# Cross attention: the row sums of a head pair made in step 1 of the next pair instead of step 0, and turned, inverted and applied one place later each

## The chip, the cores and the metric

The kernel runs on one core of a Trainium2 chip. The metric is the device time of one execution in microseconds; the kernel before took 3098.9 us (median of 3 runs, 3097.12 to 3105.09). Five engines work side by side, each through its own list of instructions in order: TensorE (PE: matmuls, PEld: its weight loads), VectorE (DVE), ScalarE (ACT), GpSimd (POOL) and SyncE (SP, which issues DMAs). They wait for one another by semaphores alone.

## What is computed

A decoder layer on x (8 x 512 x 256): self attention, cross attention to a context (8 x 1024 x 256), and a mixture of experts, each followed by a residual and a layer norm. The change lies in cross attention alone:

```python
lat, ctx = layer_norm(latents), layer_norm(context)
q = (lat @ Wq)          # 16 heads of 64, 512 queries
k, v = split(ctx @ Wkv) # 1024 keys
k = apply_rope(k, cos, sin)
attn = clip(einsum('bhnd,bhsd->bhns', q, k) * scale, -11, 11)
attn = softmax(attn)
out = einsum('bhns,bhsd->bhnd', attn, v)
return out @ Wo + bo
```

## The kernel before

Three stages run one after the other, each with its own block of engine programs: self attention, cross attention (in the profile from about 640 to 2490 us), experts. Matmuls are made of three products of split operands (suffixes h and l: high part and the rest), so each float32 result keeps its accuracy.

Cross attention loops over `ALL` = 64 head pairs, n = 8 b + m: eight batches b of eight pairs m = 0 to 7. A pair has four steps j, a step two units a; a unit is 128 of the 1024 keys times 512 queries of both heads (128 x 1024 numbers). For each unit:

- TensorE makes the scores (L892) in the two banks of slot A or B,
- ScalarE takes their exponential into SBUF (L1057), in one of five places that are reused in turn,
- GpSimd clips it to [exp(-11), exp(11)] (L864),
- TensorE multiplies it with V (`values`, L907) into the pair's o bank, and VectorE adds it up in `acc` (`added`, L1208 and L1211).

Once a pair is over, the sum over keys is missing. `sums` (L916) multiplies `acc` with ones into a side bank. On VectorE `sum_turned` transposes it in 32 x 32 blocks (L1170), which frees the side bank, and inverts one column of each block (L1172); `inverse` turns that back into a full tile (L1175); `o_scaled` (L1180) multiplies the o bank with it, which frees the o bank; ScalarE's `o_hi` (L1049) and VectorE's `o_lo` (L1184) split the result.

The rest of the work is laid between these steps as side jobs (L922, L969), each with one of two side banks, 6 and 7, taken strictly in turn: `lump(n, j)` lists them for the steps j = 0 and 2. In step 0: the second half of the keys of pair n + 1, and its queries; in step 2: the first half of the keys of pair n + 2. In addition, at m = 0 and 4 V jobs in both steps (in step 2: two, ahead of the keys), at m = 3 and 7 four V jobs in step 2 behind the keys, at m = 1 and 5 (from the second group on) a `y` job, the output projection, in step 2, at m = 5 and 6 the transposes `cx` and `lx` of the next batch's rows (L969). The sums take a side bank too, between the two lumps. A job waits until the job two places ahead of it in this order has been read out of the bank. The order is fixed by the list `order`, which the class `Slots` turns into semaphore counts. Keys are read by VectorE in `k_parts` (L1149 and L1150; the second frees the bank), then swapped across partitions by four DMAs, and joined in `k_turned` (L1155); ScalarE's `k_hi` (L1034) and GpSimd's `k_lo` (L846) split them.

TensorE's own order in a step is: scores of the next step, side jobs, values of this step, and, in step 0, the sums of the pair before. VectorE's order is written by hand: at each (j, a) the add, and then what the branches name.

Of the kernel before, what the change touches and what calls it, by code (L numbers as in the profile page):

```python
# [579 lines left out]
def cross_attention(nc, x1_dram, context, cos, sin, lg, lb, cg, cb, bo, x2_dram, ident, raw, loaded):  # L580
# [7 lines left out]
    ALL, GROUPS = S * PAIRS, S * 2  # L588
# [4 lines left out]
    with ExitStack() as ctx:  # L593
# [90 lines left out]
        order = [(key, 4 + n % 4) for n, key in enumerate(first)]  # L684
        order += [(("s", 0, 0, a), "AB"[a]) for a in range(2)]
        side = 0
        for n in range(ALL):
            for j in range(4):
                after = (n, j + 1) if j < 3 else (n + 1, 0)
                if after[0] < ALL:  # L690
                    order += [(("s", *after, a), "AB"[a]) for a in range(2)]
                if j % 2 == 0:
                    for key in lump(n, j):
                        order.append((key, 6 + side % 2))
                        side += 1
                if j == 0:
                    order.append((("o", n), 4 + n % 2))
                    if n:
                        order.append((("sum", n - 1), 6 + side % 2))
                        side += 1  # L700
        order += [(("sum", ALL - 1), 6), (("y", GROUPS - 1, 0), 7), (("y", GROUPS - 1, 1), 5)]
        slots = Slots(order, {}, ("o",))
        filled = {s: sem(f"b_filled{s}") for s in banks}
# [40 lines left out]
        def wait_drained(eng, key):  # L744
            eng.wait_ge(drained[slots.slot(key)], slots.drained(key, 0))

        def bank(key, a=0):
            return ps[:, banks[slots.slot(key)] + a, :]
# [5 lines left out]
        def fill(key, ins):  # L754
            ins.then_inc(filled[slots.slot(key)], 1)
# [14 lines left out]
        with nc.Block() as block:  # L770
# [140 lines left out]
            def sums(pe, n):  # L911
                key = ("sum", n)
                wait_free(pe, key)
                pe.wait_ge(acc_ready, unit(n, 3, 1) + 1)
                for hh in range(2):
                    mm = pe.matmul(bank(key)[hh * HD:(hh + 1) * HD, :], ones[:, :], acc[:, n % 2, hh, :],  # L916
                                   start=True, stop=True)
                fill(key, mm)
# [53 lines left out]
            @block.tensor  # L972
            def _(pe):
                for n in range(4):
                    key = ("tab", n)
                    if n == 0:
                        pe.wait_ge(table_in, 16 * 8)
                    for t in range(4):
                        mm = pe.transpose(bank(key)[:, t * P:(t + 1) * P],
                                          table[:, n // 2, 4 * (n % 2) + t, :, :].rearrange("p r n -> p (r n)"), ident[:, :])  # L980
                    fill(key, mm)
                for key in first[4:]:
                    if key[0] in ("k", "v", "q"):
                        pe.wait_ge(weights.lo_done, {"k": 1, "v": 2, "q": 3}[key[0]])
                    job(pe, key)
                scores(pe, 0, 0)
                for n in range(ALL):
                    for j in range(4):
                        if j < 3:
                            scores(pe, n, j + 1)  # L990
                        elif n + 1 < ALL:
                            scores(pe, n + 1, 0)
                        if j % 2 == 0:
                            for key in lump(n, j):
                                job(pe, key)
                        values(pe, n, j)
                        if j == 0 and n:
                            sums(pe, n - 1)
                sums(pe, ALL - 1)
                for a in range(2):  # L1000
                    job(pe, ("y", GROUPS - 1, a))
# [110 lines left out]
            def _(dve):  # L1112
# [39 lines left out]
                def k_turned(n, half):  # L1152
                    dve.wait_ge(swapped, 64 * (2 * n + half + 1))
                    wait_drained(dve, ("k", n, half))
                    dve.tensor_tensor(turned[:, half, :], turned[:, half, :], swap_to[:, :], ALU.add).then_inc(rotated, 1)  # L1155
# [18 lines left out]
                def inverse(n):  # L1174
                    link(dve.transpose(r[:, :].rearrange("p (n c) -> p n c", c=32),  # L1175
                                       rc[:, :].unsqueeze(2).broadcast_to([P, B // 32, 32])))

                def o_scaled(n):
                    dve.wait_ge(ot_ready, n)
                    drain(("o", n), dve.tensor_tensor(o[:, :], bank(("o", n)), r[:, :], ALU.mult))  # L1180

                def o_lo(n):
                    dve.wait_ge(oh_ready, n + 1)
                    dve.tensor_tensor(OT[1][:, n % PG, :], o[:, :], OT[0][:, n % PG, :].bitcast(F32), ALU.subtract  # L1184
                                      ).then_inc(ot_ready, 1)
# [51 lines left out]
                for n in range(ALL):  # L1237
                    b, m = divmod(n, PAIRS)
                    g, p = divmod(n, PG)
                    more, next_b = n + 1 < ALL, b + 1 < S  # L1240
                    for j in range(4):
                        for a in range(2):
                            at = (j, a)
                            added(n, j, a)
                            if at == (0, 0) and p == 2 and g:
                                projected(g - 1, 0)
                            if at == (0, 1) and more:
                                k_parts(n + 1, 1)
                            if at == (1, 1):
                                if p == 2 and g:  # L1250
                                    projected(g - 1, 1)
                                if more:
                                    q_lo(n + 1)
                            if at == (2, 0):
                                if more:
                                    k_turned(n + 1, 1)
                                if n >= 2:
                                    o_lo(n - 2)
                                if n:
                                    sum_turned(n - 1)  # L1260
                            if at == (2, 1):
                                if n:
                                    inverse(n - 1)
                                if n + 2 < ALL:
                                    k_parts(n + 2, 0)
                            if at == (3, 0) and n:
                                o_scaled(n - 1)
                            if at == (3, 1) and n + 2 < ALL:
                                k_turned(n + 2, 0)
                            if next_b:  # L1270
                                if m < 3 and at in ((0, 0), (1, 0)):
                                    if (m, j) == (0, 0):
                                        dve.wait_ge(ctx_in, 16 * (b + 2))
                                        dve.wait_ge(lat_in, 16 * (b + 2))
                                    for t in (4 * m + 2 * j, 4 * m + 2 * j + 1):
                                        ins = row_sums(t, rows[:, t, :])
                                    if (m, j) == (2, 1):
                                        link(ins)
                                if m == 2 and at == (3, 1):
                                    variances(0, ROWS, rows_var)  # L1280
                                if m == 3 and at == (3, 0):
                                    shifted(rows_rstd, 3 * b + 4, 0, ROWS, rows_shift)
                                if m == PAIRS - 2 and at in ((0, 0), (1, 0), (2, 1), (3, 0)):
                                    z_lo(("cx", b + 1, ((0, 0), (1, 0), (2, 1), (3, 0)).index(at)))
                                if m == PAIRS - 1 and at == (0, 0):
                                    z_lo(("lx", b + 1, 0))
                                    z_lo(("lx", b + 1, 1))
                            if b:
                                if m == 2 and at == (2, 1):
                                    out_sums(2 * b - 1)  # L1290
                                if m == 2 and at == (3, 0):
                                    variances(ROWS, ROWS + NT, out_var)
                                if m == 3 and at == (1, 0):
                                    shifted(out_rstd, b, ROWS, ROWS + NT, out_shift)
# [805 lines left out]
```

## Time and profile before

| | before |
|---|---|
| median of 3 runs | 3098.9 us (3097.12 to 3105.09) |
| profiled execution | 3100.41 us, its span 3098.7 |
| busy: TensorE, VectorE, GpSimd, ScalarE | 2758.8, 2066.4, 1562.7, 1317.2 us (89, 67, 50, 43% of the span) |
| cross attention, 640 to 2490 us | TensorE 1619.55 of 1850 us busy, VectorE 1307.32, GpSimd 1019.09, ScalarE 840.86 |
| mean granted clock of TensorE | 0.96 in the whole, 0.95 between 640 and 2490 us |

Busy time is what instructions took, summed by engine. The granted clock is the share of full speed that TensorE was given; it has two levels, and a mean between them says how much of a stretch lay on each. In a timeline each row is an instruction or a few of one kind merged; square brackets give the idle time of the engine ahead of it and what ended it.

### The profile page before, as it was taken

What the parts mean: (1) busy time and instruction counts of PE and PEld (TensorE: products, weight loads), DVE (VectorE), ACT (ScalarE), POOL (GpSimd) and SP (SyncE); (2) the same over time, 40 slices, a digit from 0 to 9 for tenths busy, and PEclk for the clock granted to TensorE, in tenths of its full rate; (3) what the DMA queues carried; (4) which work ended last, traced back from release to release, by engine and by line L of the source; (5) the groups of instructions that cost most, each with busy time, mean ns of one, the idle gap of its engine ahead of it and who ended that gap; (6) DMA issues with size and microseconds to landing.
All of it is one profiled execution on the core that took longest, in us unless ns stands there. A gap on an engine that the chain in (4) does not pass through costs nothing. (4 is left out here: it accounts for less than half of the span.)

```text
span 3098.7 us, 46399 instructions
## 1 busy us (share of the span) xinstructions
PE 2758.8 (89%) x17196; PEld 1934.8 (62%) x17244; DVE 2066.4 (67%) x3174; ACT 1317.2 (43%) x1869; POOL 1562.7 (50%) x1091
## 2 busy tenths in 40 slices
PE   8999999959888888889888889889889969999996
PEld 6888888844444544545545545545545449899995
DVE  4555555558668668668668668677667764588786
ACT  2223222234444544544544544544544432465554
POOL 3222222217546546546546556556555615588775
PEclk9999999979999999999999999999999989999998
DMA  9100000030010110110110110110100124488776
GB/s 259 21 15 15 16 15 15 15 83 22 18 38 21 33 36 24 32 35 24 31 37 22 31 38 21 31 38 21 31 18 21 31 82 150 137 235 224 215 220 181
DMA packets 163497, 197.63 MB, mean 64 GB/s; under 512 B 28353, under 2 KB 117185, under 8 KB 163265
## 3 DMA queue, kind: packets, MB, share of 16 engines
q1 hardware_dynamic: 138960, 165.39, 17.9%
q0 software_dynamic: 14304, 18.75, 3.6%
q10 hardware_dynamic: 10000, 10.38, 1.4%
q8 instruction: 146, 2.39, 0.3%
q14 instruction: 87, 0.70, 0.1%
HBM read 115.00 MB, written 45.90 MB: 52 GB/s over the span
## 5 line engine op out<-in xcount | busy, mean ns | idle before, releaser
L864 POOL TENSOR_SCALAR raw<-raw 128x1024 f32<-128x1024 f32 x410 | 549.1, 1339 | 613.0 <-ACT raw L1057 587.8
L1057 ACT ACTIVATE raw<-b_ps 128x1024 f32<-128x1024 f32 x410 | 407.0, 1022 | 465.0 <-PE b_ps L892 462.9
L1211 DVE TENSOR_TENSOR b_acc<-b_acc,raw 128x1024 f32<-128x1024 f32 x308 | 398.5, 1294 | 136.0 <-POOL raw L864 130.5
L907 PE MATMUL b_ps<-raw 128*64 128x512 f32 x1640 | 418.0, 620 | 3.1 <-POOL raw L864 3.1
L1704 PE MATMUL c_ps<-c_xT_l,c_w_h 128*128 128x256 f32 x1504 | 306.3, 287 | 6.3 <-DVEq L1946 3.8
L846 POOL TENSOR_TENSOR b_KT_l<-b_turned,b_KT_h 128x512 fp32r<-128x512 f32 x128 | 234.4, 1832 | 37.5 <-ACT b_KT_h L1034 27.4
L1704 PEld LDWEIGHTS c_ps<-c_xT_l,c_w_h 128*128 128x128 f32 x1504 | 244.6, 193 | 10.9 <-DVEq L1946 6.1
L892 PEld LDWEIGHTS b_ps<-b_QH,b_KT_h 64*128 64x128 f32 x1024 | 97.0, 186 | 224.9 <-issue 211.7
L273 POOL TENSOR_TENSOR a_Pe<-a_Sc,a_same 128x2048 f32<-128x2048 f32 x32 | 117.8, 3680 | 234.4 <-DVE a_Sc L518 161.2
L892 PE MATMUL b_ps<-b_QH,b_KT_h 64*128 64x512 f32 x1024 | 231.5, 448 | 0.5 <-ACT raw L1057 0.5
L907 PEld LDWEIGHTS b_ps<-raw 128*64 128x64 f32 x1640 | 101.1, 139 | 198.9 <-issue 185.0
L864 POOL TENSOR_SCALAR b_fifth<-b_fifth 128x1024 f32<-128x1024 f32 x102 | 140.4, 1377 | 157.8 <-ACT b_fifth L1057 151.5
L1155 DVE TENSOR_TENSOR b_turned<-b_turned,b_swap_to 128x512 f32<-128x512 f32 x128 | 177.5, 1387 | 61.6 <-DMA b_swap_to<-b_swap_from 61.6
L922 PE MATMUL b_ps<-b_wv_h,b_cT_h 128*128 128x512 f32 x256 | 118.8, 464 | 97.8 <-DVE b_swap_from L1150 56.3
L892 PE MATMUL b_ps<-b_QL,b_KT_h 64*128 64x512 f32 x1024 | 204.4, 395 | 0.0
L892 PE MATMUL b_ps<-b_QH,b_KT_l 64*128 64x512 f32 x1024 | 203.5, 393 | 0.0
L1583 POOL TENSOR_TENSOR c_w_l<-c_raw,c_w_h 128x1024 fp32r<-128x1024 f32 x82 | 167.4, 2063 | 59.4 <-ACT c_w_h L1755 59.4
L502 DVE TENSOR_REDUCE a_Sc<-a_ps 128x32 f32<-128x512 f32 x128 | 80.9, 684 | 149.8 <-PE a_ps L331 149.8
L1704 PE MATMUL c_ps<-c_xT_l,c_w_l 128*128 128x256 f32 x624 | 176.7, 283 | 0.0
L1011 ACT ACTIVATE raw<-b_ps 128x512 f32<-128x512 f32 x128 | 76.6, 598 | 216.2 <-PE b_ps L922 216.2
L1208 DVE TENSOR_TENSOR b_acc<-raw 128x1024 f32<-128x1024 f32 x38 | 74.1, 1950 | 135.2 <-POOL raw L864 135.2
L1605 POOL DMA_INDIRECT c_ys<-c_yr,c_goal_u x78 | 131.3, 1683 | 62.2 <-DMA c_ys<-c_yr,c_goal_u 46.8
(261 smaller groups left out, 7112.5 us busy)
## 6 DMA issues: line engine op xcount, KB each, us to landing
c_raw<-in_L_ffn_W_dram SPq DMA_DIRECT2D x117, 512.0 KB, 5.8
b_swap_to<-b_swap_from SPq DMA_DIRECT2D x512, 64.0 KB, 2.0
xs<-zeros ACTq DMA_DIRECT2D x1, 10140.0 KB, 58.3
c_xg<-xs SPq DMA_DIRECT2D x39, 260.0 KB, 7.1
b_rows<-in_ctx_dram SPq DMA_DIRECT2D x8, 1024.0 KB, 5.7
a_xt<-in_x_dram SPq DMA_DIRECT2D x72, 64.0 KB, 2.1
x<-a_x1t SPq DMA_DIRECT2D x64, 64.0 KB, 1.9
b_rows<-x SPq DMA_DIRECT2D x8, 512.0 KB, 6.6
```

Source lines behind the costliest of these rows:

```text
L273: pool.tensor_tensor(Pe[:, :, :].rearrange("p h (t b) -> p (h t) b", b=BI), Sc[:, t % 2].rearrange("p h t -> p (h t)").unsqueeze(2).broadc ...
L846: pool.tensor_tensor(KT[1][:, n % 2, cols], turned[:, half, :], KT[0][:, n % 2, cols].bitcast(F32), ALU.subtract).then_inc(k_ready, 1)
L864: pool.tensor_scalar(place(u), place(u), HI, LO, ALU.min, ALU.max).then_inc(clipped, 1)
L892: mm = pe.matmul(bank(key, hh), keys[own, n % 2, t * P:(t + 1) * P], query[own, n % 2, :], start=(i == 0), stop=(i == len(terms) - 1))
L907: mm = pe.matmul(bank(key)[hh * HD:(hh + 1) * HD, :], V[:, t, (2 * p + hh) * HD:(2 * p + hh + 1) * HD], place(u)[:, hh * B:(hh + 1) * B], ...
L922: mm = pe.matmul(dst, lhsT, rhs, start=(a == 0), stop=(a == len(terms) - 1))
L1057: drain(key, act.activation(place(u), both(key), ACT.Exp, scale=SCALE))
L1155: dve.tensor_tensor(turned[:, half, :], turned[:, half, :], swap_to[:, :], ALU.add).then_inc(rotated, 1)
L1211: dve.tensor_tensor(total, total, place(u), ALU.add).then_inc(acc_ready, 1)
L1583: pool.tensor_tensor(WS[m][n % 2][1][:, cols], raw[:, n % 2, m, cols], WS[m][n % 2][0][:, cols].bitcast(F32), ALU.subtract).then_inc(w_rea ...
L1605: pool.indirect_dma_start(out=ys[:, :], out_offset=bass.IndirectOffsetOnAxis(ap=goal_u[:, j % 4, t:t + 1], axis=0), in_=yr[:, j % 2, t, :] ...
L1704: mm = pe.matmul(ps[:, 2 * s + m, (hb % 2) * T:(hb % 2 + 1) * T], lhsT, rhs, start=(a == 0), stop=(a == 3 * KD - 1))
```

## The change

In step 0 of pair n the sums of pair n - 1 no longer follow the values; they follow the values of step 1. Their side bank is the same: between the lump of step 0 and that of step 2 nothing else asks for one. On VectorE the turning and inverting of the sums moves from place (2, 0) to (2, 1), where it stands behind that place's add and ahead of `k_parts`; `inverse` moves from (2, 1) to (3, 0), `o_scaled` from (3, 0) to (3, 1), ahead of `k_turned`.

```diff
                 if j == 0:
                     order.append((("o", n), 4 + n % 2))
-                    if n:
-                        order.append((("sum", n - 1), 6 + side % 2))
-                        side += 1
+                if j == 1 and n:
+                    order.append((("sum", n - 1), 6 + side % 2))
+                    side += 1
...
                         values(pe, n, j)
-                        if j == 0 and n:
+                        if j == 1 and n:
                             sums(pe, n - 1)
...
                                 if n >= 2:
                                     o_lo(n - 2)
+                            if at == (2, 1):
                                 if n:
                                     sum_turned(n - 1)
-                            if at == (2, 1):
-                                if n:
-                                    inverse(n - 1)
                                 if n + 2 < ALL:
                                     k_parts(n + 2, 0)
                             if at == (3, 0) and n:
-                                o_scaled(n - 1)
-                            if at == (3, 1) and n + 2 < ALL:
-                                k_turned(n + 2, 0)
+                                inverse(n - 1)
+                            if at == (3, 1):
+                                if n:
+                                    o_scaled(n - 1)
+                                if n + 2 < ALL:
+                                    k_turned(n + 2, 0)
```

VectorE before, in steps 2 and 3 of a pair (b_r is the tile of the turned sums, b_swap_from what the keys' bank is read into, b_OT_l the result of `o_lo`):

```order
L1211 TENSOR_TENSOR b_acc<-b_acc,raw 128x1024
L1155 TENSOR_TENSOR b_turned<-b_turned,b_swap_to 128x512
L1184 TENSOR_TENSOR b_OT_l<-b_o,b_OT_h 128x512
L1170 STREAM_TRANSPOSE b_r<-b_ps 128x512
L1172 RECIPROCAL b_rc<-b_r 128x16
L1211 TENSOR_TENSOR b_acc<-b_acc,raw 128x1024
L1175 STREAM_TRANSPOSE b_r<-b_rc 128x512
L1149 TENSOR_TENSOR b_turned<-b_ps,b_cosT 128x512
L1150 TENSOR_TENSOR b_swap_from<-b_ps,b_sinT 128x512
L1211 TENSOR_TENSOR b_acc<-b_acc,raw 128x1024
L1180 TENSOR_TENSOR b_o<-b_ps,b_r 128x512
```

VectorE in the changed kernel, the same place of the same pair:

```order
L1211 TENSOR_TENSOR b_acc<-b_acc,raw 128x1024
L1155 TENSOR_TENSOR b_turned<-b_turned,b_swap_to 128x512
L1184 TENSOR_TENSOR b_OT_l<-b_o,b_OT_h 128x512
L1211 TENSOR_TENSOR b_acc<-b_acc,raw 128x1024
L1170 STREAM_TRANSPOSE b_r<-b_ps 128x512
L1172 RECIPROCAL b_rc<-b_r 128x16
L1149 TENSOR_TENSOR b_turned<-b_ps,b_cosT 128x512
L1150 TENSOR_TENSOR b_swap_from<-b_ps,b_sinT 128x512
L1211 TENSOR_TENSOR b_acc<-b_acc,raw 128x1024
L1175 STREAM_TRANSPOSE b_r<-b_rc 128x512
L1211 TENSOR_TENSOR b_acc<-b_acc,raw 128x1024
L1180 TENSOR_TENSOR b_o<-b_ps,b_r 128x512
```

The add of unit (2, 1) now stands ahead of L1170, which frees the sums' bank, and L1175 no longer ahead of L1149 and L1150, which free the keys' bank.

TensorE before, from the values of step 0 to the scores of step 3 in a pair m = 0:

```order
L907 MATMUL b_ps<-raw 64x512 x4
L916 MATMUL b_ps<-b_acc,b_ones 64x512 x2
L892 MATMUL b_ps<-b_QH,b_KT_h 128x512 x2
L892 MATMUL b_ps<-b_QL,b_KT_h 128x512 x2
L892 MATMUL b_ps<-b_QH,b_KT_l 128x512 x2
L892 MATMUL b_ps<-b_QH,b_KT_h 128x512 x2
L892 MATMUL b_ps<-b_QL,b_KT_h 128x512 x2
L892 MATMUL b_ps<-b_QH,b_KT_l 128x512 x2
L907 MATMUL b_ps<-raw 64x512 x4
L892 MATMUL b_ps<-b_QH,b_KT_h 128x512 x2
```

TensorE in the changed kernel, the same stretch:

```order
L907 MATMUL b_ps<-raw 64x512 x4
L892 MATMUL b_ps<-b_QH,b_KT_h 128x512 x2
L892 MATMUL b_ps<-b_QL,b_KT_h 128x512 x2
L892 MATMUL b_ps<-b_QH,b_KT_l 128x512 x2
L892 MATMUL b_ps<-b_QH,b_KT_h 128x512 x2
L892 MATMUL b_ps<-b_QL,b_KT_h 128x512 x2
L892 MATMUL b_ps<-b_QH,b_KT_l 128x512 x2
L907 MATMUL b_ps<-raw 64x512 x4
L916 MATMUL b_ps<-b_acc,b_ones 64x512 x2
L892 MATMUL b_ps<-b_QH,b_KT_h 128x512 x2
```

The sums (L916) moved behind six groups of scores and the values of step 1; everything from the scores of step 3 on is as it was.

## Rows read from the trace of the kernel before

**Rows 1.** waits of TensorE's matmuls in the whole span: total us, times, longest us

```profile
PE b_ps L969 <- DVE b_swap_from L1150: 57.6, 21, 3.4
PE b_ps L922 <- DVE b_swap_from L1150: 56.3, 31, 5.0
PE b_ps L922 <- DVE b_r L1170: 49.6, 35, 1.5
...
PE b_ps L969 <- DVE b_r L1170: 19.3, 14, 1.5
PE b_ps L916 <- DVE b_swap_from L1150: 17.7, 9, 2.4
```

**Rows 2.** timeline, TensorE, pair 0: start us, duration us, engine, line, operation, tiles, shapes

```profile
1149.80 1.03 PE L916 MATMUL b_ps<-b_acc,b_ones 128*64 128x512 f32 x4
1150.76 0.50 PE L892 MATMUL b_ps<-b_QH,b_KT_h 64*128 64x512 f32 x2
...
1154.21 0.51 PE L892 MATMUL b_ps<-b_QH,b_KT_h 64*128 64x512 f32 x2
...
1158.99 0.50 PE L922 MATMUL b_ps<-b_wv_h,b_cT_h 128*128 128x512 f32 x1 [1.51 <-DVE b_r L1170]
```

**Rows 3.** timeline, GpSimd, the same pair

```profile
1152.87 1.04 POOL L864 TENSOR_SCALAR raw<-raw 128x1024 f32<-128x1024 f32 x1 [8.17 <-ACT raw L1057]
1153.99 2.33 POOL L846 TENSOR_TENSOR b_KT_l<-b_turned,b_KT_h 128x512 fp32r<-128x512 f32 x1
1156.40 1.36 POOL L864 TENSOR_SCALAR raw<-raw 128x1024 f32<-128x1024 f32 x1
1157.85 1.36 POOL L864 TENSOR_SCALAR b_fifth<-b_fifth 128x1024 f32<-128x1024 f32 x1
1159.28 2.10 POOL L864 TENSOR_SCALAR raw<-raw 128x1024 f32<-128x1024 f32 x1
```

**Rows 4.** timeline, VectorE, the same pair

```profile
1153.94 1.22 DVE L1211 TENSOR_TENSOR b_acc<-b_acc,raw 128x1024 f32<-128x1024 f32 x1 [4.48 <-POOL raw L864]
1155.09 1.78 DVE L1155 TENSOR_TENSOR b_turned<-b_turned,b_swap_to 128x512 f32<-128x512 f32 x1
1156.79 1.52 DVE L1184 TENSOR_TENSOR b_OT_l<-b_o,b_OT_h 128x512 fp32r<-128x512 f32 x1
1158.23 0.70 DVE L1170 STREAM_TRANSPOSE b_r<-b_ps 128x512 f32<-128x512 f32 x1
1158.97 0.25 DVE L1172 RECIPROCAL b_rc<-b_r 128x16 f32<-128x16 f32 x1
1159.26 1.22 DVE L1211 TENSOR_TENSOR b_acc<-b_acc,raw 128x1024 f32<-128x1024 f32 x1
1160.40 0.70 DVE L1175 STREAM_TRANSPOSE b_r<-b_rc 128x512 f32<-128x512 f32 x1
```

**Rows 5.** timeline, TensorE, pair 7

```profile
1355.63 0.51 PE L922 MATMUL b_ps<-b_wv_h,b_cT_h 128*128 128x512 f32 x1 [1.52 <-DVE b_r L1170]
...
1359.12 0.50 PE L922 MATMUL b_ps<-b_wv_h,b_cT_h 128*128 128x512 f32 x1 [1.83 <-DVE b_swap_from L1150]
```

**Rows 6.** timeline, TensorE, pair 6

```profile
1331.28 1.11 PE L969 MATMUL b_ps<-ident,b_rows 128*128 128x128 f32 x4 [2.84 <-DVE b_swap_from L1150]
```

**Rows 7.** timeline, VectorE, pair 5

```profile
1291.87 1.79 DVE L1211 TENSOR_TENSOR b_acc<-b_acc,raw 128x1024 f32<-128x1024 f32 x1
```

**Rows 8.** timeline, TensorE, pair 3

```profile
1222.77 1.08 PE L916 MATMUL b_ps<-b_acc,b_ones 128*64 128x512 f32 x4 [2.36 <-DVE b_swap_from L1150]
...
1231.18 0.50 PE L922 MATMUL b_ps<-b_wv_h,b_cT_h 128*128 128x512 f32 x1 [0.70 <-DVE b_r L1170]
```

**Rows 9.** windows of 7 us: busy us by engine (times), granted clock, DMA

```profile
1222.80:1229.80 7.00, 7.00 (x40) 3.59 (x41) 6.52 (x6) 3.51 (x5) 6.42 (x5) 1.00 0.15 37
1452.30:1459.30 7.00, 7.00 (x33) 3.30 (x35) 6.01 (x6) 2.08 (x3) 5.91 (x5) 0.76 0.16 40
```

**Rows 10.** one line's instructions, L1211: ns min/median/max, first and last start

```profile
L1211 DVE TENSOR_TENSOR b_acc<-b_acc,raw x308: 1199/1224/2300, 694.3 to 2487.0; 128x1024 f32<-128x1024 f32 x154
```

## The prediction

> **What bounds the kernel now.** I read the page first: TensorE is busy 89% of the span, VectorE 67%, GpSimd 50%, ScalarE 43%; the chain that ended last lies almost wholly in the expert stage, which the change does not touch, so it says nothing here. Then the waits of TensorE's matmuls, longest first [rows 1]. In cross attention nearly all its lost time has two causes on VectorE: L1150, the second instruction of k_parts (57.6, 56.3 and 17.7 us), and L1170, the transpose that empties a bank of sums (49.6 and 19.3 us in 49 waits, none over 1.5). It practically never waits for ScalarE or GpSimd. So a change here is worth what it does to those waits, plus what the clock makes of them. The reader should then look at one place in order of time, on three engines. I take pair 0 of the third batch (pairs are counted 0 to 7 within each of 8 batches; every batch repeats the pattern).
>
> TensorE [rows 2]: the sums of the last pair at 1149.80, scores of step 2 from 1150.76, then the values of step 1, scores of step 3 from 1154.21, then side jobs, the second of which starts only at 1158.99, 1.51 us late, because its bank is the one the sums used. GpSimd [rows 3] idles 8.17 us until the step-2 scores have been exponentiated, then runs five instructions back to back. VectorE [rows 4] idles 4.48 us until GpSimd's first clip, and then it is the late one: add at 1153.94, k_turned, o_lo, and only at 1158.23 the transpose.
>
> **The change part by part.** It adds and removes no instruction and no DMA, and the side banks are filled in the same order as before; only places move.
>
> 1. TensorE issues the sums after the values of step 1 instead of step 0. The step-2 scores then begin at 1149.80 and not 1150.76, 0.96 us earlier; step 3 begins when it did. GpSimd waited for nothing but those scores, and VectorE for GpSimd, so both chains of [rows 3, 4] start 0.96 us earlier. This is a gain hidden in the change.
>
> 2. On VectorE the add of unit (2,1) now stands ahead of the transpose. What does it cost there? Start to start it took 1.14 us at 1159.26. But there it had just got ahead of GpSimd: the clip that started 0.02 us later took 2.10 instead of 1.04. Where GpSimd is already at work, the instruction of VectorE is the one that stretches: k_turned took 1.78 and o_lo 1.52 beside GpSimd's 2.33 and 1.36, though they have half the elements of the add that took 1.22. Moved up, the add would be issued right at the end of o_lo (1158.23 in old time), while GpSimd's clip of 1157.85 runs to 1159.21. I let it wait for that and then work 1.08: 2.05 us start to start. The bounds are 1.14 (no waiting) and 2.3, the longest add of all [rows 10]. I take 2.05, since the clip and the add move together by the same 0.96 and so meet as the rows stand.
>
> The Trainium skill, in GPSIMD Engine Reference, section Specifications, says that GpSimd's way into SBUF is shared with VectorE and that instructions of VectorE with two SBUF inputs contend. By that rule the add waits, and the transpose out of PSUM (0.70 at 1158.23, with a clip running beside it) does not: the trace agrees with both.
>
> 3. So the sums' bank is released 2.05 - 0.96 = 1.09 us later than now. Places where this is the last wait: the v job of pair 0 (7 batches) and of pair 4 (8), the y job of pair 1 (7) and, in the last batch, of pair 5 (1): 23 places, 25 us. Their stall grows from 1.5 to 2.6 us.
>
> 4. inverse leaves the stretch ahead of k_parts (0.73 us start to start). k_parts ends earlier by 0.96 + 0.73 + 1.14 - 2.05 = 0.78 us. Where a job waits for it behind one that waits for the sums, the second wait decides. Pair 7 [rows 5]: the two stalls are 1.52 and 1.83; the first job starts 1.09 later, the second can start at most 1.83 - 1.09 = 0.74 earlier: 7 x -0.74 = -5 us. Pair 6 [rows 6], stall 2.84: 7 x -0.78 = -5.5 us. Pair 5 [rows 7] has bias instructions on GpSimd between its clips and VectorE's add took 1.79 already; GpSimd there can't start 0.96 earlier, since an add of VectorE holds it, I reckon only 0.2, and the moved add must wait for its clip: 7 x +0.2 = +1 us (bounds -0.8 and +1). Pair 3 [rows 8]: the 2.36 us stall of the sums goes, since they come after 3.5 us of other matmuls; but VectorE and GpSimd are both late there with layer-norm work, k_parts ends where it did, and the gained time is waited for in front of the first v job (about 5.5 us instead of 0.7). 8 x -0.3 = -2 us (bounds -1 and +1 each).
> Sum of stalls: 25 - 5 - 5.5 + 1 - 2 = +13.5, say +13 us.
>
> 5. o_scaled and k_turned one place later: hidden. Between the last clips of a pair, which o_scaled's add waits for, and the values that need its bank, TensorE issues values, a step of scores (with values 3.45 us from start to start in [rows 2]) and side jobs; o_scaled itself is short, and k_turned now stands farther from its swap, so its waits for the DMA shrink on an engine that isn't the bound. The cover is thinnest in pair 2, where VectorE has layer-norm sums as well; if it failed there, 0.7 us (o_scaled, by the equally large transpose of [rows 4]) in 8 pairs, 5 us in all.
>
> 6. The clock. After the 1.51 us stall the granted clock stays 1.00; after stalls of 2.37 us, six alike in pair 3, it fell three times (mean 0.76 in the 7 us behind the one at 1452.23, 1.00 behind the one at 1222.77) [rows 9]: the lower level is 1.2 GHz, the other 2.4. In the 0.76 stretch 33 matmuls are recorded where the other has 40, which is 7/40 x 7 = 1.2 us lost; by the clock (1 - 0.76) x 7 = 1.7. I take 1.5 us for a fall. The 23 stalls of step 3 grow to 2.6 us: with a little more than the half seen at 2.37 I expect 14 of them to fall, against none now. Some go: pair 6's two stalls shrink from 4.4 to 3.6 in all, and the three after pair 3's sums vanish, though its long stall makes others: -2. 12 x 1.5 = 18 us. Bounds: 0 (none) and 23 x 1.7 = 39.
>
> The Trainium skill, in TensorE: Matmul & The Clock Gate, section Terms, counts the penalty of throttled time as that time x (1 - K/N), thus half of it: 1.7 us for the fall above, and the sum would be 33 us and not 31.
>
> Sum: +13 + 18 = +31 us. The profiled execution took 3100.41 us (span 3098.7 and 1.7 around it), 1.5 above the median 3098.9 of three runs that lie from 3097.1 to 3105.1. 3100.4 + 31 = 3131; beside the median, 3130 us.
>
> **The rivals.**
> A, faster. The moved add doesn't wait for GpSimd and costs 1.14 as at 1159.26. Its place is VectorE between o_lo and the transpose; it decides wherever GpSimd's clip (3,0) has ended before o_lo, or starts after the add. Then the sums are late by only 0.18 (23 places, +4 us), and k_parts comes 1.69 earlier: pair 7 7 x -1.65, pair 6 7 x -1.69, pair 5 7 x -0.8, pair 3 8 x -0.8, with the +4 together -31 us; with four falls fewer (-6) it ends at -37: 3063, beside the median 3062. For it: the median add takes 1.22 [rows 10]. Against it: that is the length beside an idle GpSimd or just ahead of it; right at the end of o_lo GpSimd has work in a row until 1161.38 [rows 3]. The turning point is a moved add of about 1.6 us.
> B, almost no change. The stalls grow as worked out, but the added falls are as many as those that go: 3100.4 + 13 = 3113, beside the median 3112. For it: three of six at 2.37 stayed at 1.00. Against it: the other three.
> C, heavier. All 23 stalls fall, at 1.7 us each, and pair 6 gives back its two: 13 + 39 - 3 = +49: 3149. For it: the step from 1.5 (none falls) to 2.37 (half do) is steep, and 2.6 is farther on. Against it: three of six at 2.37.
> That nothing moves is excluded: the order of instructions changes in all 63 pairs.
>
> **How the numbers follow.** Forecast 0.60 (own range 3115 to 3145), A 0.12, B 0.18, C 0.10. A difference of 0.3%, 9 us, is what a measurement of this kernel can tell. Faster: A, 0.12. Within 0.3% (3090 to 3108): the lower part of B and what lies between A and B, 0.13. Slower 0.75. The range 3098 to 3150 leaves out A and what lies beyond C, some 0.2, and takes in B.
>
> **What would show it.** Right: the matmuls' waits for L1170 grow from 69 to about 100 us or more in total, with single ones of 2.6, while those for L1150 shrink; the add ahead of L1170 is recorded with some 2.1 us and not 1.2; VectorE's idle time before the step-2 add is 3.5 us in pair 0 and not 4.48; the granted clock between 640 and 2490 us is under the present 0.95; L916 is not waited for any more in pair 3. Wrong: an add of 1.2 us ahead of L1170 (then A), a granted clock as before (then B), or a new wait of L907 for L1180 (o_scaled late, step 5). What would upset the whole sum is TensorE waiting for clips.

## The result: 41 us slower

| | before | changed |
|---|---|---|
| median of 4 runs | 3099.95 us (3097.12 to 3105.09) | 3140.62 us (3130.48 to 3147.04) |
| ratio, 95% interval | | 1.0126 (1.0096 to 1.0157) |
| profiled execution, its span | 3100.41, 3098.7 us | 3141.8, 3140.1 us |
| mean granted clock | 0.959 | 0.946 |
| busy: TensorE, VectorE, GpSimd, ScalarE | 2758.8, 2066.4, 1562.7, 1317.2 us | 2789.6, 2085.2, 1567.6, 1317.9 us |

The median before is of the three runs named above and a fourth, 3101.01 us. The spans differ by 41.4 us. From the first to the last matmul of cross attention, called the loop below, it is 1848.1 us before and 1887.8 after: 39.7 of the 41.4 lie in the stage that was changed.

The waits of TensorE's matmuls in the changed kernel, which answer to [rows 1] (total us, times, longest us):

```profile
PE b_ps L922 <- DVE b_r L1170: 123.8, 38, 5.2
PE b_ps L969 <- DVE b_r L1170: 42.5, 14, 3.5
PE b_ps L969 <- DVE b_swap_from L1150: 24.4, 21, 2.0
...
PE b_ps L922 <- DVE b_swap_from L1150: 20.1, 16, 5.3
...
PE b_ps L907 <- DVE b_o L1180: 4.8, 8, 1.1
```

For the transpose that frees the sums' bank it is 166.3 us and not 68.9, for k_parts 44.5 and not 131.6 (L916 no longer waits at all for it), and 4.8 us are new, the values that wait for o_scaled. Together 215.6 against 200.5: 15 us more. That is less than half of the loss.

The same pair as in [rows 2 to 4], in the changed kernel. VectorE, then GpSimd, then the row of TensorE at which the wait ends (start us, duration us, engine, line, operation, tiles, shapes, idle time ahead and what ended it):

```profile
1153.31 1.23 DVE L1211 TENSOR_TENSOR b_acc<-b_acc,raw 128x1024 f32<-128x1024 f32 x1 [3.62 <-POOL raw L864]
1154.45 1.79 DVE L1155 TENSOR_TENSOR b_turned<-b_turned,b_swap_to 128x512 f32<-128x512 f32 x1
1156.16 1.52 DVE L1184 TENSOR_TENSOR b_OT_l<-b_o,b_OT_h 128x512 fp32r<-128x512 f32 x1
1157.61 2.05 DVE L1211 TENSOR_TENSOR b_acc<-b_acc,raw 128x1024 f32<-128x1024 f32 x1
1159.59 0.70 DVE L1170 STREAM_TRANSPOSE b_r<-b_ps 128x512 f32<-128x512 f32 x1
...
1152.24 1.04 POOL L864 TENSOR_SCALAR raw<-raw 128x1024 f32<-128x1024 f32 x1 [7.33 <-ACT raw L1057]
...
1157.22 1.36 POOL L864 TENSOR_SCALAR b_fifth<-b_fifth 128x1024 f32<-128x1024 f32 x1
...
1160.34 0.50 PE L922 MATMUL b_ps<-b_wv_h,b_cT_h 128*128 128x512 f32 x1 [2.65 <-DVE b_r L1170]
```

Three things are to be read here. VectorE waits 3.62 us for the first clip instead of 4.48: the early scores did bring the chains forward, by 0.86. The add ahead of the transpose starts while the clip of 1157.22 runs until 1158.58, and takes 2.05 us instead of 1.22; it does so in 47 of 63 pairs. And the v job waits 2.65 us instead of 1.51.

The add's length goes with who is ahead in every kernel here. Of the 384 adds of this form in the loop of the changed kernel 64 take 1.8 us or more, and in all 64 an instruction of GpSimd had begun before the add and ran beside it; before there are 21.

A lone stall is called here one of the 23 places of step 3 of the prediction, where a job waits for the sums' bank and the next one waits for nothing. Behind them the granted clock, which answers to [rows 9]; it is 1.00 behind all 23 before (busy us by engine with the number of instructions, granted clock, DMA share, GB/s):

```profile
1160.40:1167.40 7.00, 7.00 (x26) 4.16 (x28) 2.64 (x5) 0.60 (x1) 0.16 (x1) 0.76 0.01 2
1187.40:1194.40 7.00, 7.00 (x38) 5.08 (x40) 6.65 (x11) 0.00 (x0) 0.19 (x1) 0.76 0.16 40
```

What the lower level does to matmuls is seen in the first of them. Those of one form start 0.24 us apart ahead of the fall and 0.42 behind it:

```profile
1161.15 0.40 PE L922 MATMUL b_ps<-b_wv_h,b_cT_h 128*128 128x512 f32 x1
1161.39 0.47 PE L922 MATMUL b_ps<-b_wv_l,b_cT_h 128*128 128x512 f32 x1
...
1162.51 0.63 PE L922 MATMUL b_ps<-b_cT_l,b_wk_h 128*128 128x512 f32 x1
1162.93 0.63 PE L922 MATMUL b_ps<-b_cT_h,b_wk_l 128*128 128x512 f32 x1
```

Of the 23 lone stalls 18 are followed by a fall now. Counted over the loop, TensorE was at the lower level for 178 us (36 stretches) before and for 250 us (56 stretches) after. The 39.7 us fall into two parts: TensorE is idle 14.7 us longer in the loop, and its 8272 matmuls there, the same number in both kernels, are recorded as busy for 25.0 us longer. These 25.0 us go with the 71 us more at the lower level: 0.35 us for each.

### The profile page after: what moved, and what is told of

It is laid out like the page before. It is cut to its first block and busy times, and to the rows that moved or that the text cites. A ratio compares the mean times of both kernels' runs of the same rounds, so it can differ in the third digit from the quotient of the medians.

```text
span 3140.1 us, 46461 instructions
## 1 busy us (share of the span) xinstructions
PE 2789.6 (89%) x17244; PEld 1963.3 (63%) x17244; DVE 2085.2 (66%) x3174; ACT 1317.9 (42%) x1869; POOL 1567.6 (50%) x1091
## 5 line engine op out<-in xcount | busy, mean ns | idle before, releaser
L1211 DVE TENSOR_TENSOR b_acc<-b_acc,raw 128x1024 f32<-128x1024 f32 x308 | 427.2, 1387 | 113.3 <-POOL raw L864 108.2
L846 POOL TENSOR_TENSOR b_KT_l<-b_turned,b_KT_h 128x512 fp32r<-128x512 f32 x128 | 237.3, 1854 | 37.3 <-ACT b_KT_h L1034 27.2
L1155 DVE TENSOR_TENSOR b_turned<-b_turned,b_swap_to 128x512 f32<-128x512 f32 x128 | 159.1, 1243 | 28.1 <-DMA b_swap_to<-b_swap_from 28.0
```

Source lines behind the costliest of these rows:

```text
L846: pool.tensor_tensor(KT[1][:, n % 2, cols], turned[:, half, :], KT[0][:, n % 2, cols].bitcast(F32), ALU.subtract).then_inc(k_ready, 1)
L1211: dve.tensor_tensor(total, total, place(u), ALU.add).then_inc(acc_ready, 1)
```

## Experiments

Each kernel was timed in rounds against the kernel before on the same chip; the ratio is to that one.

### TensorE's half alone

```diff
-                        if j == 0 and n:
+                        if j == 1 and n:
                             sums(pe, n - 1)
```

(with the place of the sums in `order`; VectorE as before)

> TensorE's half of the change alone: the sums behind the values of step 1, VectorE's order as before. My account (T: the loss is the add moved ahead of the transpose, the sums' later place on TensorE is a gain): both chains start 0.96 us earlier, so each of the 23 lone stalls of 1.5 us shrinks to about 0.6, pair 7 and pair 6 gain 0.96 each: stalls -22 -14 = about -36 us, some falls of the clock less, in all 3045 to 3065 us. Rival R1 (the later sums are what costs, since the transpose then waits for them): not faster than 3100, and VectorE's transpose waits for L916.

3047.5 us, ratio 0.984 (0.981 to 0.987): faster than before by 51 us, within what was expected. The waits for L1170 fell to 54 us, those of pairs 0 and 4 from 1.51 to 0.67:

```profile
PE b_ps L922 <- DVE b_r L1170: 42.5, 38, 3.0
...
PE b_ps L969 <- DVE b_r L1170: 11.9, 14, 1.0
```

So the sums' later place on TensorE was a gain, and the loss of the whole change is on VectorE.

### VectorE's half alone

The changed kernel with `order` and `sums` as before.

> VectorE's half alone: the sums on TensorE behind the values of step 0 as before, turning, inverting and applying one place later. T: the sums' bank is released by the full cost of the add later, without the 0.96 us given back: lone stalls of 3.4 to 3.6 us instead of 1.5, 23 x 2.05 = +47 us of stalls, less what k_parts gains without the shift (pair 7 and 6: about +0.2 each), and all of them bring the clock down: 3165 to 3190 us, slower than the whole change (3141). Rival R1: faster than the whole change, at most 3120.

3177.9 us, ratio 1.0267 (1.0231 to 1.0302), as expected. Its lone stalls are 3.48 to 3.5 us (3.37 the last one), and 177.4 us go to L1170:

```profile
PE b_ps L922 <- DVE b_r L1170: 129.2, 38, 3.5
PE b_ps L969 <- DVE b_r L1170: 48.2, 14, 3.5
```

The halves add up as far as this can be told: by their ratios -1.6% and +2.7% give +1.1%, the whole change made +1.3%, and the difference lies within the intervals.

### Only the transpose back at its old place

```diff
                                 if n >= 2:
                                     o_lo(n - 2)
-                            if at == (2, 1):
                                 if n:
                                     sum_turned(n - 1)
+                            if at == (2, 1):
                                 if n + 2 < ALL:
                                     k_parts(n + 2, 0)
```

> The changed kernel with one place undone: sum_turned at (2,0) again, ahead of the add; sums on TensorE, inverse and o_scaled as in the change. T: the sums' bank is free 2.05 us earlier than in the changed kernel and 0.96 earlier than before; k_parts ends 1.7 us earlier than before. 3020 to 3045 us, and faster than the kernel with TensorE's half alone by the 0.73 us that inverse took ahead of k_parts in some 29 places (about 20 us). Rival R2 (inverse and o_scaled one place later are what costs): slower than TensorE's half alone.

3014.5 us, ratio 0.9721 (0.9691 to 0.975), 6 us under the range expected. One place of one group of instructions is worth 126 us against the changed kernel, and the later inverse and o_scaled are a gain of 33 us over TensorE's half alone, where about 20 were expected: the waits for L1150 and L1170 shrink by 18 us, and 37 us less are spent at the lower level, which the 20 had left out. In pair 7 the two stalls are 0.68 and 1.08 where [rows 5] have 1.52 and 1.83:

```profile
1324.74 0.50 PE L922 MATMUL b_ps<-b_wv_h,b_cT_h 128*128 128x512 f32 x1 [0.68 <-DVE b_r L1170]
...
1327.49 0.50 PE L922 MATMUL b_ps<-b_wv_h,b_cT_h 128*128 128x512 f32 x1 [1.08 <-DVE b_swap_from L1150]
```

The first is 0.84 shorter (the early scores), the second 0.75 (inverse gone from in front of k_parts).

### The clip beside the moved add left out

```diff
-                            pool.tensor_scalar(place(u), place(u), HI, LO, ALU.min, ALU.max).then_inc(clipped, 1)
+                            part = place(u)[:, 0:16] if (j, a) == (3, 0) else place(u)
+                            pool.tensor_scalar(part, part, HI, LO, ALU.min, ALU.max).then_inc(clipped, 1)
```

> The changed kernel, but GpSimd clips only 16 of the 1024 columns of unit (3,0) in each pair: the one clip beside which the moved add stands is left out but for its first columns; scores beyond the bound go unclipped there. T (the moved add waits for that clip, 0.9 us): the add ahead of the transpose takes about 1.2 us, the lone stalls of TensorE shrink from 2.64 to about 1.7, and the later waits for k_parts too: 23 x 0.9 + up to 29 x 0.9 of stalls less, and the falls behind lone stalls mostly gone: 3065 to 3095 us. Rival R5 (the add is slow for another reason, as its place behind o_lo, or the stalls come from the order of VectorE alone): the add stays at 2.0, the time within 8 us of 3141.

3076.4 us, ratio 0.9923 (0.9895 to 0.9952): 64 us less than the changed kernel by a clip that GpSimd, which is idle for half of the time, makes for 16 columns only; the kernel leaves out a part of the computation, so it is a probe and no remedy. The add ahead of the transpose takes 1.21 us (median of 63, and over 1.9 in 3) where it took 2.05. The same pair 0, VectorE, GpSimd and the v job:

```profile
1144.18 1.21 DVE L1212 TENSOR_TENSOR b_acc<-b_acc,raw 128x1024 f32<-128x1024 f32 x1
...
1143.79 0.52 POOL L865 TENSOR_SCALAR b_fifth<-b_fifth 128x16 f32<-128x16 f32 x1
...
1146.07 0.50 PE L923 MATMUL b_ps<-b_wv_h,b_cT_h 128*128 128x512 f32 x1 [1.79 <-DVE b_r L1171]
```

The lone stall is 1.79 us and not 2.65. The waits for the transpose, whose line is L1171 here, are 134.6 us and not 166.3:

```profile
PE b_ps L923 <- DVE b_r L1171: 98.0, 38, 5.0
PE b_ps L970 <- DVE b_r L1171: 36.6, 14, 3.5
```

So the 126 us of the last experiment are of two kinds. About half is the add's wait for GpSimd. The other half, 62 us from here to the kernel with the transpose at its old place, is there although the add takes its 1.21 us: the sums' bank is still released an add later, and the lone stalls are 1.79 us and not 0.66 to 0.68.

### Work in the stalls, so that the clock stays up

```diff
+            def bridge(pe, n):
+                for i in range(6):
+                    pe.matmul(bank(("o", n))[0:HD, :], noughts[:, :], wk[0][:, 0:512], start=False, stop=False)
...
+                if n and (key[0] == "y" or key[0] == "v" and key[2] == 7):
+                    bridge(pe, n)
                 wait_free(pe, key)
```

> The changed kernel with six matmuls on a tile of zeros (fp32r, 64 x 512, into the running o bank, where they add nothing) ahead of each of the 23 jobs whose bank the sums used and that wait for it alone (v in pairs 0 and 4, y in pairs 1 and 5). About 1.4 us each, so all of it lies within a stall of 2.6 to 3.2 us: the jobs start when they did, but TensorE is idle for only 1.2 to 1.8 us. T (the falls of the clock behind these stalls are a term of their own, 1.5 us each): the granted clock stays 1.00 there, about 18 to 20 falls fewer, 3105 to 3120 us against 3141. Rival R4 (the falls are a by-product that costs nothing, the next wait takes them up): within 5 us of 3141.

3121.7 us, ratio 1.0063 (1.0041 to 1.0084), against 1.0126 (1.0096 to 1.0157): 19 us less by adding work that computes nothing. The lone stalls of pairs 0 and 4 are 1.25 to 1.27 us, all 23 are 2.1 at most, and none is followed by a fall, where 18 were. In the loop there are 39 stretches at the lower level and not 56, 188 us and not 250; the granted clock is back at 0.95, the value before, from 0.93. The time is 2 us short of the range expected. The edit does more than was meant: the condition on `y` also holds in pair 5 of seven batches, where the y job waits for nothing, so 42 of the 180 added matmuls stand in no stall.

```profile
640.00:2510.00 1870.00, 1659.44 (x8404) 937.13 (x8404) 1324.39 (x1583) 839.95 (x1110) 1028.46 (x701) 0.95 0.11 30
```

In the changed kernel:

```profile
640.00:2530.00 1890.00, 1644.28 (x8224) 934.94 (x8224) 1326.96 (x1586) 840.36 (x1111) 1027.46 (x701) 0.93 0.11 30
```

The loop is 17.8 us shorter for 62 us less at the lower level, 0.29 each, the added matmuls outside the stalls already paid for. This excludes R4.

### Turning and inverting early, where VectorE is idle

TensorE as before; `sum_turned` and `inverse` right behind `q_lo` at (1, 1), and nothing of them ahead of `k_parts`.

> The opposite of the change: TensorE as before, VectorE turns and inverts the sums in step 1, right behind q_lo, where it sat idle 4.5 us before the first add of step 2. T: the waits for L1170 (69 us before) all but vanish, and k_parts is 1.76 us earlier (sum_turned 1.03 and inverse 0.73 no longer ahead of it) in 29 places, 50 us at most, of which some is taken up by other waits; falls of the clock mostly gone (up to -50): 2950 to 3010 us. Rival R3 (TensorE would simply wait elsewhere, for clips or exponentials, so the loop's pace is set by GpSimd and ScalarE): 3060 or more, with new waits of L907 for L864 or of L892 for L1057.

3086.2 us, ratio 0.996 (0.9942 to 0.9979). This missed the range by 76 us. The waits for L1170 (68.9 us) are gone, but those for k_parts grew from 131.6 to 176.3, and those for o_lo from 4.0 to 20.2:

```profile
PE b_ps L969 <- DVE b_swap_from L1150: 80.3, 21, 5.0
PE b_ps L922 <- DVE b_swap_from L1150: 77.5, 31, 5.0
...
PE b_ps L922 <- DVE b_OT_l L1184: 20.2, 9, 4.0
PE b_ps L916 <- DVE b_swap_from L1150: 18.5, 9, 2.4
```

It wasn't R3's clips or exponentials either. The timeline of pair 0 tells it, VectorE first, then GpSimd:

```profile
1153.91 0.71 DVE L1175 STREAM_TRANSPOSE b_r<-b_rc 128x512 f32<-128x512 f32 x1
1156.00 2.36 DVE L1211 TENSOR_TENSOR b_acc<-b_acc,raw 128x1024 f32<-128x1024 f32 x1 [1.37 <-POOL raw L864]
1158.28 1.52 DVE L1155 TENSOR_TENSOR b_turned<-b_turned,b_swap_to 128x512 f32<-128x512 f32 x1
1159.72 1.52 DVE L1184 TENSOR_TENSOR b_OT_l<-b_o,b_OT_h 128x512 fp32r<-128x512 f32 x1
1161.17 2.05 DVE L1211 TENSOR_TENSOR b_acc<-b_acc,raw 128x1024 f32<-128x1024 f32 x1
1163.15 0.68 DVE L1149 TENSOR_TENSOR b_turned<-b_ps,b_cosT 128x512 f32<-128x512 f32 x1
...
1154.87 1.04 POOL L864 TENSOR_SCALAR raw<-raw 128x1024 f32<-128x1024 f32 x1 [8.19 <-ACT raw L1057]
1155.99 1.29 POOL L846 TENSOR_TENSOR b_KT_l<-b_turned,b_KT_h 128x512 fp32r<-128x512 f32 x1
1157.36 1.90 POOL L864 TENSOR_SCALAR raw<-raw 128x1024 f32<-128x1024 f32 x1
1159.34 1.36 POOL L864 TENSOR_SCALAR b_fifth<-b_fifth 128x1024 f32<-128x1024 f32 x1
```

From the end of the first clip (1155.91) to k_parts (1163.15) it is 7.24 us. In [rows 3, 4], with transpose, reciprocal and inverse in between, VectorE is ready for k_parts after 7.22 (1153.91 to the end of L1175 at 1161.10, and 0.03); there it then waits another 1.05 us for TensorE. In pair 7, where it waits for nothing in either kernel, the two are 7.23 and 7.23 us (clips end at 1350.55 before and 1350.24 here). The kernel before, pair 0 and pair 7, then the changed order, pair 7:

```profile
1162.15 0.69 DVE L1149 TENSOR_TENSOR b_turned<-b_ps,b_cosT 128x512 f32<-128x512 f32 x1 [1.05 <-issue]
...
1357.78 0.69 DVE L1149 TENSOR_TENSOR b_turned<-b_ps,b_cosT 128x512 f32<-128x512 f32 x1
...
1357.47 0.68 DVE L1149 TENSOR_TENSOR b_turned<-b_ps,b_cosT 128x512 f32<-128x512 f32 x1
```

Nothing was saved, for now both adds of VectorE there stretch, to 2.36 and 2.05 us from 1.22 each. The first starts 0.01 us behind GpSimd's L846 and takes 2.36, where in [rows 3, 4] it started 0.05 ahead of it and took 1.22 while L846 took 2.33. Adds of 1.8 us or more are 111 of the loop's 384 here and 21 before. The two engines take turns, and what VectorE did in the transposes it did in GpSimd's turn.

### The transpose behind the first add, and o_lo behind k_parts

The changed kernel with `sum_turned` at (2, 0) right behind the add, ahead of `k_turned`, where VectorE would stand waiting for GpSimd's turn:

> The changed kernel with sum_turned right behind the add of (2,0), ahead of k_turned, where VectorE stands idle until GpSimd's k_lo is done; the rest as in the change. T: the transpose out of PSUM costs nothing there, the sums' bank is free about 2 us earlier than with the transpose behind o_lo, so the 56 us of waits for L1170 (in the kernel with the transpose back at its old place, 3014 us) all but vanish, while k_parts ends where it did, since the add behind o_lo then waits for GpSimd's clip: a part of the saved waits comes back as waits for k_parts in pairs 3, 5, 6 and 7. 2975 to 3000 us. Rival R6 (VectorE's order is full: each microsecond moved ahead of k_turned delays k_turned, o_lo and k_parts): 3014 or more, with waits for L1150 larger by 1 us in 29 places.

3019.8 us, ratio 0.9736 (0.9705 to 0.9766): no difference to the kernel with the transpose at its old place (0.9721) that the intervals would show, and 20 us over the range. What was to be hidden is hidden; k_turned shrinks from 1.79 to 0.69:

```profile
1133.87 1.22 DVE L1211 TENSOR_TENSOR b_acc<-b_acc,raw 128x1024 f32<-128x1024 f32 x1 [3.62 <-POOL raw L864]
1135.11 0.72 DVE L1170 STREAM_TRANSPOSE b_r<-b_ps 128x512 f32<-128x512 f32 x1
1135.86 0.25 DVE L1172 RECIPROCAL b_rc<-b_r 128x16 f32<-128x16 f32 x1
1136.15 0.69 DVE L1155 TENSOR_TENSOR b_turned<-b_turned,b_swap_to 128x512 f32<-128x512 f32 x1
```

TensorE's waits are 121.5 us in all (63.6 and 57.9, all for L1150), where the kernel with the transpose at its old place has 148.3: 27 us less. But they come in one piece. In pair 6 two stalls of 0.66 and 2.09 there are one of 2.82 here:

```profile
1304.67 1.12 PE L969 MATMUL b_ps<-ident,b_rows 128*128 128x128 f32 x4 [2.82 <-DVE b_swap_from L1150]
```

and the loop has 34 stretches at the lower level, 166 us, instead of 20 with 100. TensorE is idle 19.6 us less in it, as 5 us of new waits for o_lo come against the 27, and busy 25.4 us more for the same matmuls: that is what had been gained, and more.

With o_lo behind `k_parts` as well, except in pairs 1 and 5:

> As the kernel before it in this list, and o_lo behind k_parts instead of ahead of it, except in pairs 1 and 5, whose y job needs it. T: k_parts ends 1.0 to 1.4 us earlier in pairs 3, 6 and 7 (22 places), 22 to 30 us, and some falls of the clock go: 2940 to 2975 us. Rival R6 (no gain, since the add of (2,1) then waits for its clip on GpSimd instead): within 10 us of the kernel before it in this list, with the add idle for a clip in these pairs.

2988.8 us, ratio 0.9636 (0.9606 to 0.9667). 31 us faster than the last one, which excludes R6 for this step; the absolute number is 14 us over the range, as its start was 20. Pair 6's stall is 1.57 us and not 2.82; 19 stretches at the lower level, 99 us. Pair 5's stall grew from 3.5 to 4.0 and one of 1.1 us is new in pair 7's first step.

Into the long stalls that are left, matmuls on zeros:

> The fastest kernel so far (turning behind the first add of step 2, o_lo behind k_parts; 2989 us) with matmuls on zeros in its long stalls for k_parts: 14 ahead of the second cx job in pair 5 (stall 4.0 us), 12 ahead of the second v job in pair 3 (3.86), 5 ahead of the second lx job in pair 6 (1.57), 0.23 us each. T (a long stall in one piece costs twice, once as idle time and again by the clock): the jobs start when they did, the 18 falls of this kernel's loop shrink to 4 to 8, some 60 to 85 us less at half speed, 25 to 35 us in all: 2950 to 2967 us. Rival R4 (the falls cost nothing of their own): within 5 us of 2989.

2966.2 us, ratio 0.9582 (0.9556 to 0.9607): the fastest kernel, 131 us under the kernel before. 5 stretches at the lower level are left in the loop, 29 us, four of them at its two ends, and the granted clock from 640 to 2355 us is 0.99.

```profile
640.00:2355.00 1715.00, 1608.72 (x8453) 904.59 (x8453) 1237.48 (x1583) 840.50 (x1111) 1063.51 (x706) 0.99 0.13 33
```

The time lies at the upper end of what was expected. The gain over the last one is 22 us by the medians (2988.8 less 2966.2), but the two were timed on different chips, and by the ratios it is 17 us: short of the 25 to 35 given for it either way. Between the profiled executions the loop is 25.4 us shorter, for 14 stretches and 71 us less at the lower level.

## Why the prediction came out as it did

The side was right, and the size nearly: +41 us where +31 was forecast, 3141 for 3130, inside the range. In part that is luck, as misses of several us in steps 3, 4 and 5 offset one another. By its steps:

1. Scores and chains earlier by 0.96: the idle time of VectorE shrank by 0.86 in pair 0. TensorE's half alone shows the gain as a whole. But in pair 1 the step failed. There GpSimd's clip comes forward into the add of step 1 and waits for it; it took 1.56 us:

```profile
1178.22 1.20 DVE L1211 TENSOR_TENSOR b_acc<-b_acc,b_fifth 128x1024 f32<-128x1024 f32 x1
...
1178.76 1.56 POOL L864 TENSOR_SCALAR raw<-raw 128x1024 f32<-128x1024 f32 x1 [2.56 <-ACT raw L1057]
```

The prediction saw that for pair 5 and not for pair 1, whose stall became 3.0 to 3.3 us in six of seven batches and not 2.6.

2. The moved add: forecast 2.05 us start to start, recorded 2.05 long and 1.98 start to start. So the transpose came 1.98 - 0.86 = 1.12 us later in pair 0, where 2.05 - 0.96 = 1.09 was forecast. The short clip shows that it is the clip that makes the add long.

3. The 23 lone stalls: forecast +25 us, measured +30. Pairs 0 and 4 +16.9 (2.64 for 1.51, as worked out), pair 1 +11.1 for 7.6, and the one of pair 5 in the last batch +2.2 for 1.1, as it was 1.22 before and not 1.5.

4. k_parts earlier, by the waits for L1150 and L1170: pair 7 forecast -5, measured -5.0; pair 6 -5.5, measured -7.7; pair 5 +1, measured -2.4; pair 3 -2, measured -4.3: its stall of 2.36 went, and the one in front of the first v job is 5.0 us (forecast 5.5). A single wait of 1.1 us in pair 2 went too. Together the forecast was -11.5 and the runs show -20.5. Sum of all stalls, with the next step's: forecast +13, measured +15.

5. o_scaled hidden: nearly. The new wait for L1180 is 4.8 us in 8 places, seven of them 0.52 us in pair 3's first step and one 1.15 us at the end of the last batch: just the 5 us named for the case that the cover fails, which the sum had put at nothing.

6. The clock is the term that was mis-sized: forecast 12 falls more at 1.5 us, 18 us; measured 20 stretches and 71 us more at the lower level, and 25.0 us for them. The number of falls was too low, not their price, which is 1.25 us each. 18 of the 23 lone stalls fell, not 14; pair 7, which the prediction left out, falls in all 7 batches where it did in 4, as its two stalls of 1.5 and 1.8 became one of 2.65; the last stall of pair 5 falls in 5 batches and not 3; and 3 falls in pair 3 went. The Trainium skill (TensorE: Matmul & The Clock Gate, Terms) counts half of the time at the lower level; by that the estimate would be 36 us for the 71. The runs show 25.0 here and, between the kernel before and TensorE's half alone, 21.1 us less busy time for 42 us less at the lower level, which is the half.

Of the rivals, A hung on the moved add taking 1.14 us. The kernel with the short clip is near to its case and took 3076, where A gave 3062: its stalls in pairs 0 and 4 are 1.80 us (A: 1.7), but the one in front of pair 3's first v job stays at 4.98, and its stalls in pair 1 are 2.4 and not 1.7. So A failed by its condition, and its mechanism would have held but for pairs 1 and 3. B (no more falls than go) is excluded by the count, 56 stretches for 36, and by the added matmuls: they take away falls and 19 us with them. C is as near to the measured time as the forecast is, 3149 and 3130 for 3141: of its 23 falls 18 came, and its price of 1.7 us was too high.

## What to carry to other kernels

Where two engines take turns at SBUF, an instruction's cost can depend on who is a hundredth of a microsecond ahead; put there what reads PSUM or is short, and keep a long two-input instruction out of the stretch ahead of the one that frees a bank. Moving work into an idle stretch of an engine gained nothing where it had stood in the other engine's turn. And look at the length of each of TensorE's stalls, not at their sum. Behind the 22 lone stalls of 1.5 us the clock never fell; of those of 2.6 us and more 18 of 23 were followed by a fall, which cost 1.25 us on average on top. Length is not all of it: three of eight stalls of 2.64 us in pair 4 brought no fall, and one of 1.87 in pair 7 did in five of six batches where the transpose stood behind the first add, while two of 0.68 and 1.08 in its place brought none. So two short stalls were better than one long one here, and matmuls on zeros in a long one paid.

## What the runs showed of the hardware

Semaphores are not the only thing by which one engine here holds up another: VectorE and GpSimd also take turns. The turns are strict enough to be read off durations. The same add takes 1.22 us where it starts first, 2.05 where it starts beside a running clip and 2.36 where it starts 0.01 us behind L846. A clip takes 1.04 us alone and 1.90 to 2.10 where it starts behind an add. The transpose out of PSUM takes 0.70 to 0.72 in each kernel. The Trainium skill says in GPSIMD Engine Reference, Specifications, that VectorE's instructions with two SBUF inputs contend with GpSimd; all durations above agree. I had not expected that by these turns a saving of 1.7 us of VectorE's work (TensorE as before, turning early) would come to nothing.
